# Joined gate and experts, an earlier join of the maxima in the first attention layer, and a first output stage with bias, x and beta added by TensorE

## What was changed

The gate and the experts become one stage: the sort begins while the gate's logits are made, weights of the first two experts are loaded ahead of the rows, the blank rows are written from a smaller tile, and each row is normalised once instead of twice. The turns of the keys move from experts 2 to 6 to experts 0 to 4, with two of them before expert 0, so that the sorted fields are unpacked after expert 4's output. The hidden layer takes 489 columns instead of 512. In the first attention layer the scans and the join of the maxima come about a quarter of a chunk earlier in VectorE's order, and the sums of pairs one quad earlier. The first output stage adds bo, and x plus beta, in PSUM by matmuls (the two rows in three bf16 parts each), makes the choice of the node's own value in one instruction, takes the statistics of a tile in the loop, loads five tiles of v at a time and has no hardware loop over 26 tiles but 25 written out; the second output stage is written out likewise. The combine stage keeps all gathered rows and cleans a batch of five tiles with six instructions (before: eight). The core of the diff:

```diff
+                def early_phase(p, e):
+                    if p < CHUNKS:
+                        make_ohT(2 * p + 1)
+                    relations(p, 0)
+                    scans(e)
+                    accumulate(e - 1, 2, 0)
+                    product(p, 0)
+                    accumulate(e - 1, 2, 1)
+                    head_sums(p, 0)
+                    join(e)
+                    relations(p, 1)
+                    accumulate(e - 1, 3, 0)
+                    product(p, 1)
+                    accumulate(e - 1, 3, 1)
+                    head_sums(p, 1)
+                    if p < CHUNKS:
+                        make_ohT(2 * p + 2)
+                    rescale(e)
+                    weight(e, 0)
+                    relations(p, 2)
+                    product(p, 2)
+                    accumulate(e, 0, 0)
+                    head_sums(p, 2)
+                    accumulate(e, 0, 1)
+                    weight(e, 2)
+                    onehot(e, 2)
+                    relations(p, 3)
+                    accumulate(e, 1, 0)
+                    product(p, 3)
...
+                def early_phase(p, e):
+                    q_of_edges(p, 0)
+                    turn_scores(e)
+                    sums(e - 1, 2)
+                    turn_maxima(e)
+                    q_of_edges(p, 1)
+                    sums(e - 1, 3)
+                    q_of_edges(p, 2)
+                    sums(e, 0)
+                    q_of_edges(p, 3)
+                    sums(e, 1)
+
...
+                def message(t):
+                    if t >= NT:
+                        return
+                    u = t % 2
+                    if t >= 2:
+                        dve.wait_ge(mT_psum, t - 1)
+                    nc.vector.tensor_tensor(msg[:, u, :].rearrange("p (h d) -> p h d", h=H),
+                                            c.acc[:, t, 0:D].rearrange("p (h d) -> p h d", h=H),
+                                            z[:, t, :].unsqueeze(2).broadcast_to([P, H, D // H]), ALU.mult).then_inc(scaled, 1)
+                    dve.wait_ge(v_loaded[t // VT], 16)
+                    dve.wait_ge(scaled, t + 1)
+                    nc.vector.scalar_tensor_tensor(msg[:, u, :], vt[:, t, :], empty[:, t, 0:1], msg[:, u, :], ALU.mult,
+                                                   ALU.add).then_inc(msg_done, 1)
+
...
+                for t in range(NT):
+                    message(t + 2)
+                    dve.wait_ge(out_psum, t + 1)
+                    dve.wait_ge(hn_ready, t + 1)
+                    nc.vector.tensor_tensor(y[:, t, :], pO[t % 2][:, :], hn[:, t % 2, :], ALU.add).then_inc(out_done, 1)
+                    if t:
+                        nc.vector.bn_stats(c.stats[:, t - 1, :], y[:, t - 1, :]).then_inc(norm.stats, 1)
+                    dve.wait_ge(out_done, t + 1)
+                nc.vector.bn_stats(c.stats[:, NT - 1, :], y[:, NT - 1, :]).then_inc(norm.stats, 1)
...
+                norm_of_stats(nc, dve, c, norm)
+                dve.wait_ge(loaded, 32)
+                for t in range(NT):
+                    dve.wait_ge(scaled_y, t + 1)
+                    nc.vector.tensor_tensor(y[:, t, :], y[:, t, :], gamma[:, :], ALU.mult).then_inc(affine, 1)
+                    if t:
+                        dve.wait_ge(base_psum, t)
+                        dve.wait_ge(affine, t)
+                        nc.vector.tensor_tensor(c.x[:, t - 1, :], y[:, t - 1, :], pB[(t - 1) % 2][:, :],
+                                                ALU.add).then_inc(final, 1)
...
+                    nc.tensor.matmul(pO[t % 2][:, :], ones[:, :], rows[:, 0:D], start=True, stop=False)
...
+                    nc.tensor.matmul(pB[t % 2][:, :], ones[:, :], rows[:, D:2 * D], start=True, stop=False)
+                    nc.tensor.matmul(pB[t % 2][:, :], c.ident[:, :], c.x[:, t, :], start=False,
+                                     stop=True).then_inc(base_psum, 1)
...
+                load_weights(0)
+                load_weights(1)
+                sp.wait_ge(sent, NT * 16)
+                load_tokens(0)
+                load_tokens(1)
...
+                    if t == COUNTS_AT:
+                        sort_counts_tensor(nc, pe, c, s, b)
...
+                def turn_keys(e, place):
+                    m = TURN_AT.get((e, place))
+                    if m is not None:
+                        sort_turn_tensor(nc, pe, c, s, b, m, sort_source(b, m))
...
+                for m in range(2):
+                    sort_turn_tensor(nc, pe, c, s, b, m, sort_source(b, m))
...
-                            last = nc.tensor.matmul(pH[f % 2][:, :], w1[u][:, k, f * P:(f + 1) * P], xT[:, k, :],
+                            last = nc.tensor.matmul(pH[f % 2][:, 0:CAP], w1[u][:, k, f * P:(f + 1) * P], xT[:, k, 0:CAP],
...
+                    nc.scalar.activation(gT[t % 2][:, :, :].rearrange("p c n -> p (c n)"), pT[t % 2],
+                                         ACT.Copy).then_inc(gT_ready, 1)
+                    normalised(t + 2)
...
+                        choose()
+                    for e in range(EX):
+                        if TURN_AT.get((e, 2)) == point - 10:
+                            outputs(e)
+
...
+                    mine = y[:, b * G:(b + 1) * G, :]
+                    x = c.x[:, b * G:(b + 1) * G, :]
+                    endless, number = mask[:, 0, :, :], mask[:, 1, :, :]
                     dve.wait_ge(weighted, (b + 1) * G)
-                    st.link(nc.vector.tensor_tensor(good, whole, whole, ALU.is_equal))
-                    st.link(nc.vector.copy_predicated(kept, good, whole))
-                    st.link(nc.vector.tensor_scalar(good, kept, LIMIT, None, ALU.is_gt))
-                    st.link(nc.vector.copy_predicated(kept, good, limit[:, 0, :, :]))
-                    st.link(nc.vector.tensor_scalar(good, kept, -LIMIT, None, ALU.is_lt))
-                    st(nc.vector.copy_predicated(kept, good, limit[:, 1, :, :]))
+                    st(nc.vector.tensor_scalar(endless, mine, 0.0, 0.0, ALU.mult, ALU.not_equal))
+                    st(nc.vector.tensor_scalar(near[:, :, :], mine, 1e4, -1e4, ALU.min, ALU.max))
+                    st(nc.vector.tensor_tensor(number, mine, mine, ALU.is_equal))
...
```

More of the change, by code:

```diff
@@ L1204, in _ @@
                     weight(e, 2)
+                for p in range(CHUNKS + 2):
+                    if layer == 0:
+                        early_phase(p, p - 1)
+                    else:
+                        late_phase(p, p - 1)
                 dve.wait_ge(acc_done, PAIRS)
@@ L1366, in stage_output, with stage_second_output @@
+def stage_second_output(nc, c, sem, dram, weights):
+    H = HB
+    T = "L1_out_"
+    Wo, bo = weights
     with ExitStack() as ctx:
@@ L1408, in _ @@
                 sp.dma_start(b[:, :], bo.rearrange("(o n) -> o n", o=1).broadcast_to([P, D])).then_inc(loaded, 16)
[L1409 to L1417, removed]
             @block.vector
@@ L1421, in _ @@
                 st = Steps(dve, steps)
-                sums = c.acc[:, :, D:D + H]
-                st(nc.vector.tensor_scalar(empty[:, :, :], sums, 0.0, None, ALU.is_equal))
-                st.link(nc.vector.tensor_scalar(z[:, :, :], sums, 1e-30, None, ALU.max))
+                st.link(nc.vector.tensor_scalar(z[:, :, :], c.acc[:, :, D:D + H], 1e-30, None, ALU.max))
                 st.link(nc.vector.reciprocal(z[:, :, :], z[:, :, :]))
-                dve.wait_ge(loaded, 64 if layer == 0 else 32)
@@ new lines, in _ @@
+                message(0)
+                message(1)
+                for t in range(NT):
+                    message(t + 2)
+                    dve.wait_ge(out_psum, t + 1)
+                    nc.vector.tensor_tensor(part[:, t % 2, :], pO[t % 2][:, :], b[:, :], ALU.add).then_inc(projected, 1)
+                    dve.wait_ge(projected, t + 1)
+                    nc.vector.tensor_tensor(c.x[:, t, :], part[:, t % 2, :], c.x[:, t, :], ALU.add).then_inc(out_done, 1)
+                dve.wait_ge(out_done, NT)
@@ L1494, in step @@
[L1494 to L1511, removed]
+                for t in range(NT):
+                    act.wait_ge(mT_psum, t + 1)
+                    if t >= 2:
+                        act.wait_ge(out_psum, t - 1)
+                    nc.scalar.activation(mT[t % 2][:, :, :].rearrange("p c n -> p (c n)"), pT[t % 2][:, :],
+                                         ACT.Copy).then_inc(mT_ready, 1)
@@ L1513, in _, with turn @@
             @block.tensor
             def _(pe):
[L1515 to L1521, removed]
+                pe.wait_ge(loaded, 32)
+                def turn(t):
+                    if t >= NT:
+                        return
+                    pe.wait_ge(msg_done, t + 1)
+                    if t >= 2:
+                        pe.wait_ge(mT_ready, t - 1)
@@ L1530, in step @@
+                for t in range(NT):
+                    turn(t + 1)
                     pe.wait_ge(mT_ready, t + 1)
-                    pe.wait_ge(projected, t + 1)
```

(107 more changed lines are left out.)

487 lines of the change are left out of this document (261 added, 226 removed).

## What the kernel has to compute

```python
# first attention layer, 4 heads (the second has 8, no relations, no gamma and beta)
scores = jnp.einsum('ehd,ehd->eh', Q[dst], mod_k) / D ** 0.5
seg_max = jax.ops.segment_max(scores, dst, num_segments=N)
ex = jnp.exp(scores - seg_max[dst])
w = ex / denom[dst]
agg = jax.ops.segment_sum(w[:, :, None] * V[src], dst, num_segments=N)
msgs = jnp.where(deg[:, None, None] > 0, agg, V)
x = msgs.reshape(N, H * D) @ Wo + bo + node_features
return (x - mu) / jnp.sqrt(var + 1e-05) * gamma + beta
# experts, E = 8, capacity C = 489, hidden 1024
idx = jnp.argmax(jax.nn.softmax(x @ gate_w + gate_b), axis=-1)
pos = (jnp.cumsum(one_hot, axis=0) * one_hot).sum(-1).astype(jnp.int32) - 1
buf = jnp.zeros((E, C, D)).at[idx, pos_safe].set(x, mode='drop')
ybuf = relu(buf @ w1 + b1) @ w2 + b2
y = jnp.nan_to_num(ybuf[idx, pos_g] * (prb * kept)[:, None], nan=0.0, posinf=10000.0, neginf=-10000.0)
```

## Where the time went without the edit

| what | value |
|---|---|
| time of the kernel, median of 3 runs | 2481.29 us (2476.58 to 2483.77) |
| the profiled execution: its time, its span | 2469.23 us, 2466.5 us |
| busy share of the span: PE, DVE, ACT, POOL | 68%, 75%, 58%, 41% |
| first attention stage (DVE's first and last instruction) | 234.8 to 922.2 us |
| first output stage | 923.8 to 1040.6 us |
| gate | 1042.0 to 1134.9 us |
| experts, with the sort for the second layer | 1139.4 to 1434.9 us |
| combine | 1436.2 to 1498.9 us |
| DVE and ACT busy between 500 and 780 us, in the first attention | 263.5 and 259.4 of 280 us |

### Profiler output for the unedited kernel

How to read it: one execution, slowest core, us unless ns; L and a number is a source line. 1 busy time by engine, 2 the same in 40 slices (tenths; PEclk the granted TensorE clock), 3 DMA queues, 4 the chain that set the end, 5 groups by cost and what they waited for, 6 DMA issues and landing times. The chain is left out here.

```text
span 2466.5 us, 37975 instructions
## 1 busy us (share of the span) xinstructions
PE 1675.7 (68%) x8599; PEld 1123.3 (46%) x8599; DVE 1858.9 (75%) x3856; ACT 1423.5 (58%) x5186; POOL 1014.2 (41%) x1067
## 2 busy tenths in 40 slices
PE   3864677787887756051999903957777777767198
PEld 0432455555555543050666601535555555544066
DVE  5877899999999957823545386879999999975731
ACT  1421498999999983250212211249999999983231
POOL 1322666666766700003000050077777777730013
PEclk9886798989998988555999956979999899988599
DMA  2112877777777832013222111277777777750131
GB/s 79 52 39 74 247 223 218 228 213 236 233 231 228 212 50 65 29 50 140 87 93 90 60 58 45 93 237 229 225 224 222 224 224 224 222 105 7 39 117 40
DMA packets 157932, 352.25 MB, mean 143 GB/s; under 512 B 32387, under 2 KB 68072, under 8 KB 157234
## 3 DMA queue, kind: packets, MB, share of 16 engines
q0 software_dynamic: 74048, 240.50, 33.2%
q1 hardware_dynamic: 83698, 109.61, 14.2%
HBM read 316.05 MB, written 33.95 MB: 142 GB/s over the span
## 5 line engine op out<-in xcount | busy, mean ns | idle before, releaser
L986 POOL DMA_INDIRECT L_att_ring<-kv_table,other_node x880 | 862.1, 980 | 494.9 <-issue 253.1
L1260 ACT ACTIVATE L_att_ring<-L_att_ring 128x64 f32<-128x64 f32 (+1 forms) x3520 | 803.4, 320 | 0.1
L1341 PE MATMUL L_att_pA<-L_att_ring,L_att_oh 128*128 128x260 f32 (+1 forms) x1760 | 515.2, 435 | 173.7 <-DVE L_att_ring L1145 61.9
L1341 PEld LDWEIGHTS L_att_pA<-L_att_ring,L_att_oh 128*128 128x128 f32 x1760 | 344.8, 211 | 295.9 <-issue 246.3
L1303 PE MATMUL L_att_pQ<-q_place,L_att_ohT 128*128 x2640 | 388.4, 294 | 47.5 <-issue 26.5
L1303 PEld LDWEIGHTS L_att_pQ<-q_place,L_att_ohT 128*128 128x128 bf16 x2640 | 253.0, 104 | 159.1 <-issue 98.0
L1052 DVE TENSOR_TENSOR L_att_ring<-L_att_pQ,L_att_ring 128x1024 f32<-128x1024 f32 x220 | 267.4, 1215 | 23.3 <-DMA L_att_ring<-kv_table,other_node 14.5
L1061 DVE TENSOR_REDUCE L_att_s<-L_att_ring 128x16 f32<-128x1024 f32 (+1 forms) x220 | 266.1, 1210 | 0.5
L1159 DVE TENSOR_TENSOR sums<-L_att_pA,sums 128x260 f32 (+1 forms) x440 | 185.9, 423 | 54.7 <-PE L_att_pA L1341 32.8
L1246 ACT ACTIVATE L_att_oh<-iota,low_of_node 128x128 f32<-128x128 f32 x664 | 209.6, 386 | 0.0
L1917 POOL DMA_INDIRECT combine_y<-expert_out,place x25 | 39.9, 1596 | 306.8 <-PEq L1909 296.4
(11 more groups left out here) (428 smaller groups left out, 2535.6 us busy)
## 6 DMA issues: line engine op xcount, KB each, us to landing
L_att_rows<-low_of_edge SPq DMA_DIRECT2D x112, 256.0 KB
experts_w<-in_L_ffn_w SPq DMA_DIRECT2D x16, 1024.0 KB
L_att_rows<-type_of_edge SPq DMA_DIRECT2D x56, 256.0 KB
L_att_ring<-kv_table,other_node POOLq DMA_INDIRECT x880
kv_table<-L_qkv SPq DMA_DIRECT2D x52, 256.0 KB, 2.0
L_att_starts<-segment_starts SPq DMA_DIRECT2D x336, 4.0 KB
expert_in<-gate_zeros SPq DMA_DIRECT2D x4, 1024.0 KB
experts_x<-expert_in SPq DMA_DIRECT2D x8, 512.0 KB
```

Source lines behind the costliest of these rows:

```text
L986: nc.gpsimd.indirect_dma_start(out=ring[:, sl % RING, 0:2 * D], out_offset=None, in_=dram.kv, in_offset=bass.IndirectOffsetOnAxis(ap=c.oth ...
L1260: last = nc.scalar.activation(v, v, ACT.Copy, scale=ring[:, i, 2 * D + h:2 * D + h + 1])
L1341: last = nc.tensor.matmul(pA[gp % 2][:, :], oh[j][:, i, :], ring[:, gq % RQ * QUAD + i, D:2 * D + H], start=i % 2 == 0, stop=i % 2 == 1)
```

## On the chip

New time over old: 0.9537, so faster.

The changed kernel takes 2366.31 us (median; 2363.46 to 2367.44) against 2481.32 us (2476.58 to 2483.77) for the kernel before: a ratio of 0.9537 (95% interval 0.952 to 0.9554), 115 us faster. The forecast was 2385 us in a range of 2345 to 2430. So what follows accounts for 101 of the 115 us; no trace shows where the rest lies.

A forecast was written before the change was run, and what follows sets the result against it. Stages run one after another behind barriers, so savings add, each by what bounds its stage: 12 + 30 + 18 + 14 + 6 + 16 = 96 us, so 2385 us, with 2345 to 2430 in 8 cases of 10.

The forecast's parts named there:

- six terms: Savings by stage: attention 12, first output 30, gate and experts' start 18, unpacking 14, columns and gate loop 6, combine/second output 16 us.
- 18 of these 27 us: Gate and experts: of the wait between last scatter (1134.9) and sort's counts (1161.7), some 18 us go.
- Forecast 14 of 17 us: End of experts: unpacking from 1419.2 to 1436.2 us moves behind earlier experts, saving 14 of 17 us.
- Forecast 6: Gate and experts: 23 columns fewer and the shorter gate loop give about 6 us.
- ceiling of 31 us: First attention: DVE's wait for gathers, 1.1 us a chunk over 28 chunks, as most to gain; 12 us expected.
- The feared opposite: First attention: DVE waits for unweighted sums, 4 us x 28 = 112 us, about 2497 us; chance of slower 0.03.
- four pieces of DVE's work: First output: bias add (10.9 us), beta add (10.5), empty-flag multiplication (same size) and statistics pass leave; about 30 us.
- possible new limit: First output: TensorE gets more work at a low clock and may become the limit of the loop.
- these 10.5 us: First output: the beta add, 10.5 us, leaves DVE, counted within the stage's saving of about 30 us.
- Forecast 16 for both: Combine and second output: written out and with fewer instructions, about 16 us together.

## Looking back

### Why the prediction was right

**The main cause.** The kernel became 115 us faster (2481.3 to 2366.3 us) because four stages in a row, with barriers between them, each became shorter: the gate with the experts by 37.8 us of the profiled executions, the first attention by 24.7, the first output stage by 24.3 and the combine stage by 15.0, with 6.4 more in the second output stage. What one stage gained was not taken back by the next. The second layer's projection and attention, whose code is the same, took 7.3 us more in this pair of traces, but that stretch moved by as much among the runs of the changed kernel and its variants (737 to 744 us), so no run shows that it belongs to the change. The prediction had 96 us and 2385 us from the same list of stages; its direction and its range held. Of its six terms three were too small (the attention's order by half), one was exact and two were somewhat too large. That its sum lies within 5 us of the 101 us between the two traces is in part luck: terms too small by some 20 us in all, terms too large by 7 us and the 7.3 us of the second layer partly cancel.

- **Gate and experts.** The prediction read that the last rows were sent at 1134.9 us while expert 0's hidden layer waited until 1162 us for the sort that was begun behind them, and took 18 of these 27 us away. It was 18.1: 27.3 to 9.2 us. The sort's place is the larger part: with it put back behind the choice, the hidden layer began 29.9 us behind the last rows, and the kernel took 20.8 us more. With the sort early but the first weights asked for only once the rows had been sent, and ahead of the rows' own loads, it began 16.7 us behind them: the rows came 7.4 us later, and the kernel took 4.8 us more by the medians. So moving the weights without the sort would have gained nothing here, and moving the sort without the weights some 11 of the 18 us.
- **Unpacking the sorted fields earlier.** Forecast 14 of 17 us; 12.6 went (17.3 to 4.75 between the last output and the first gather). With the sort's turns through TensorE put back to later experts and the unpacking to the stage's end, those 12.6 us were there again, the experts ran 1.5 us faster, and the kernel took 7 to 11 us more. The step is right and its size slightly high.
- **Fewer columns and a shorter gate loop.** Forecast 6; 8.4 measured, 4.1 in the experts' matmuls and 4.3 in the gate. No run put either back. The 489 columns for 512 fit the first: the hidden products were busy for 5.4 us less (115.7 to 110.3), and the turns in earlier experts cost the 1.5 us named above. In the gate's loop TensorE was busy for 31.62 of 32.0 us after and 32.62 of 34.0 before, both at a granted clock of 0.50, so normalising each row once had little to win there. Not foreseen: the sending of the rows took 1.3 us more, with the sort beside it.
- **The attention's order: the step that failed most, by size.** The prediction took DVE's waits for gathers as a ceiling of 31 us and expected 12, without a number for the discount. The stage became 24.7 us shorter: DVE did the same 612 us of work in 664.3 instead of 689.0 us. Between 300 and 800 us its waits for gathers went altogether (24.8 us to none), in the whole stage they fell from 42.7 to 10.3, and two fifths of ScalarE's wait for the score difference went too (40.1 to 23.7). With the old order alone put back, the waits were there again (28.0 and 43.1 us), the stage took 694.2 us and the kernel 26 us more. So the waits shared one cause, the late join, and most of them went with it. The feared opposite, that DVE would wait 4 us a chunk for sums not yet weighted, appeared at about a ninth of its size: a new wait ahead of the sums, 0.46 us a chunk (10.1 us in 22 chunks), which the old order does not have. What ended it the trace does not show.
- **First output stage: right in sum, wrong in one term.** Forecast 30 from four pieces of DVE's work taken away; 24.3 measured, though DVE's work did fall by 30.8 us (93.4 to 62.6). The bias, the empty flags and the pass of statistics left DVE or went into its loop, and the part of the stage ahead of the last loop became shorter by 28 us; no run put these three back one by one. The addition of beta did not pay: it left DVE, 0.42 us a tile, but what replaces it on TensorE, at a granted clock of 0.52, holds each tile until 1.47 us are over where it took 1.28 before, so the last loop rose from 31.85 to 35.65 us. With x plus beta on DVE again, in the same written-out loop, that loop took 28.3 us, and the kernel was 6 to 10 us faster than the changed one. The prediction named TensorE as a possible new limit and yet counted these 10.5 us as a gain.
- **Combine and second output.** Forecast 16 for both; 21.4 measured, 15.0 and 6.4. DVE's work in the combine stage fell by 16 us (54.2 to 38.1), and DVE is what sets that stage's length once the first batch of rows is there: 54.0 us before and 39.0 after. The gathers' issue also became cheaper, 1.60 to 1.20 us in the mean, but the first batch came no sooner by it (8.4 us after the first gather in both). No run took these two stages apart, so that the fewer instructions are the cause is read from the traces alone.

### What to carry to other kernels

Between barriers the question is what the next engine is waiting for at the seam: work that only has to be done sometime (a sort, loads of weights, unpacking) belongs beside the stage that keeps another engine busy, and every prerequisite of the seam has to move, or the latest sets the start. When a full engine shows short waits that repeat in every chunk and share one cause, reordering can win most of them. Before an addition moves from VectorE to TensorE, set the time of its matmuls at the clock granted in that very loop beside the 0.4 us that it took.

### What the runs showed of the hardware

An fp32 product of 128x256 with the identity, two matmuls, took 1.22 us in a loop where the granted clock was 0.52, against 0.42 us for the DVE addition of the same tile. TensorE was busy for 94% of that loop (33.95 of 36.0 us), and its single identity matmuls lay between 379 and 795 ns, median 634. The same loop on DVE took 28.3 us where this one took 35.65. In the loop of the messages just ahead, of other matmuls, TensorE was busy for 45.83 of 50.0 us at a granted clock of 0.91. The prediction had expected a low clock, but not that it would cost more than the work it replaced.

The time of issuing an indirect gather on GpSimd depended on the VectorE instruction that ran beside it. The timeline of the combine stage after the change, POOL and DVE, where the cleaning of the first batch begins:

```profile
1356.89 0.95 POOL L2053 DMA_INDIRECT combine_y<-expert_out,place  x1 [0.30 <-issue]
...
1359.40 1.21 POOL L2053 DMA_INDIRECT combine_y<-expert_out,place  x1 [0.30 <-issue]
...
1359.67 0.82 DVE L2072 TENSOR_SCALAR combine_near<-combine_y 128x1280 f32<-128x1280 f32 x1
...
1360.40 1.48 DVE L2073 TENSOR_TENSOR combine_mask<-combine_y 128x1280 int32<-128x1280 f32 x1
...
1360.91 1.80 POOL L2053 DMA_INDIRECT combine_y<-expert_out,place  x1 [0.30 <-issue]
...
1361.92 1.62 DVE L2075 COPY_PREDICATED combine_y<-combine_mask,combine_near 128x1280 f32<-128x1280 int32 x1
```

An issue with DVE idle takes 0.94 to 0.99 us. The one at 1360.91 begins inside a TENSOR_TENSOR of two operands, which ends at 1361.88, and it ends 0.83 us behind that, at 1362.71. The one at 1359.40 has a TENSOR_SCALAR over its end, which ends at 1360.49, and it ends 0.12 us behind that, at 1360.61. The rest of the stage repeats it, before and after: an issue that begins inside a TENSOR_TENSOR, a COPY_PREDICATED or a TENSOR_SCALAR (twice also 0.13 us ahead of a TENSOR_TENSOR) ends about 0.8 us behind the end of that instruction (0.78 to 0.83, where no TENSOR_SCALAR follows within it); one into whose course a TENSOR_SCALAR comes, and not only into its last 0.2 us, ends 0.11 or 0.12 us behind that one; and the fills of constants ahead of the first batch in the kernel before delayed none (0.95 to 1.00 us beside them). So the same issue took 1.60 us in the mean beside the cleaning of before, where a COPY_PREDICATED with a TENSOR_SCALAR behind it comes twice in each batch (1.5 to 2.2 us for an issue that meets both), and 1.20 us beside the new one, where it comes once. The Trainium skill, "SBUF — State Buffer", section "Who interferes with whom", says that VectorE and GpSimd share a pair of ports, that a VectorE instruction with two inputs in SBUF keeps GpSimd from reading, and that one in a two-port mode blocks it until its end. The trace agrees with both, in that the issue ends behind the instruction (0.83 us behind the TENSOR_TENSOR, 0.12 behind the TENSOR_SCALAR); that the TENSOR_SCALAR ran in such a mode is an inference from its time, 0.82 us where a TENSOR_TENSOR of the same size took 1.48. The same passage takes a two-operand TENSOR_TENSOR not to stall DMAs that GpSimd issues; for these indirect gathers the measurement differs, and decides: 1.80 us instead of 0.95.
